# Top-2 choice in two halves, sets spread over the experts, down weights and first x loaded before the last stage

### Which function is being tuned?

```python
x = x + mixture(layernorm(x))          # 4096 tokens of 512, 8 experts, top 2, one shared expert
x = x + wkv(decay, bonus, k=layernorm(x), v=ctx)          # a recurrence over 256 steps, 16 sequences
x = x + rms(ffn(layernorm(x), fp4 gate/up, fp4 down))     # hidden size 1408

def bitlinear(x, w, nw):               # used twice in every expert, and twice in the shared one
    xn = rmsnorm(x, nw)
    xq = round(xn * 127 / max|xn|) * max|xn| / 127
    wq = sign_or_zero(round(w / mean|w|)) * mean|w|
    return xq @ wq
def mlp(x): g, u = split(bitlinear(x, wg)); return bitlinear(silu(g) * u, wd)
# mixture: probs = softmax(rmsnorm(x) @ W_gate); top 2 of 8 experts; each expert takes its
# first 384 tokens; shared expert times sigmoid(x @ W_shared_gate) for every token
# fp4: weight[o, i] = LUT[nibble] * scale[i // 128, o]
```

### Which lines change?

Choice and norms go in halves of 16 tiles (24 and 8 before); the statistics of groups 4 to 7 and both sets of norm factors stand behind the first choice. Only groups 1 and 3 are turned by TensorE, so two more transposed groups are loaded. Three sets instead of five are rounded ahead of the experts' loop (one ahead of the logits' shift, two behind it), the fourth and fifth in iterations -2 and -1; signs of sets 3 and 4 in iterations -1 and 0. All three tiles of an expert's gather share one semaphore. The down words and scales are loaded in iteration 6, the first x group in iteration 7, and VectorE splits the scales and decodes parts 0 and 1 of the down weights at the end of the mixture stage; parts 2, 3 and the tail follow in iterations -3 and -2 of the last stage. Some buffers become shared by both stages (`middle`, `late`).

```diff
-        dve.wait_ge(self.total, m + 1)
+        dve.wait_ge(self.total, m + 1 if m >= self.FRONT else 3 if m < 3 else self.FRONT)
...
-    CHUNKS = ((0, 3 * NT // 4), (3 * NT // 4, NT))
+    CHUNKS = ((0, NT // 2), (NT // 2, NT))
+    TURNED = (1, 3)
...
-        xg = sb("xg", [P, RING, ST, H], F32)
+        held = RING * ST * H
+        xg = p.middle[:, 0:held].rearrange("p (r j h) -> p r j h", r=RING, h=H)
...
-                    if g % 2:
+                    if g in TURNED:
                         return
...
+                    if r == E - 2:
+                        sp.wait_ge(qT_psum, E * ST)
+                        sp.dma_start(dec_d.low, t["d_scale_rows"]).then_inc(w_in, 16)
+                        sp.dma_start(dec_d.words, t["d_words"]).then_inc(w_in, 16)
+                    if r == E - 1:
+                        sp.wait_ge(p.decoded, dec.GATE_UP_STEPS)
+                        sp.dma_start(p.late[:, 0:G * H].rearrange("p (j h) -> p j h", h=H), x_view[:, 0:G, :]).then_inc(p.x_first, 16)
...
                 statistics(2)
                 statistics(3)
-                statistics(4)
-                statistics(5)
                 dve.wait_ge(const, N_CONST)
                 squares_of(0)
                 choose(0)
-                statistics(6)
                 factors_of_norms(0)
-                statistics(7)
+                for g in range(R // 2, R):
+                    statistics(g)
                 squares_of(1)
+                factors_of_norms(1)
                 choose(1)
-                factors_of_norms(1)
...
-                for m in range(sets.FRONT):
-                    sets.dve_round(dve, m, set_total(m))
...
                     dve.wait_ge(gain_up_in[e % 2], 16 * (e // 2 + 1))
+                    dve.wait_ge(gathered[r], 32 * ST * (e // RING + 1))
                     for j in range(ST):
-                        dve.wait_ge(gathered[r][j], 32 * (e // RING + 1))
...
+                sets.dve_round(dve, 0, set_total(0))
                 shift_logits()
+                sets.dve_round(dve, 1, set_total(1))
+                sets.dve_round(dve, 2, set_total(2))
...
-                    if late(r + 5):
-                        dve.wait_ge(q2T_ready, 2 * r + 2)
+                    if r + 5 < sets.N:
+                        wait(dve, q2T_ready, 2 * r + 2)
                         sets.dve_round(dve, r + 5, set_total(r + 5))
...
                 for chunk in chunks:
                     chunk()
+                dve.wait_ge(w_in, 64)
+                dec_d.split(dve, kdec, 1, 5 * H)
+                dec_d.down(dve, kdec, 0)
+                dec_d.down(dve, kdec, 1)
...
-                for m in range(sets.FRONT):
-                    sets.act_sign(act, m)
+                sets.act_sign(act, 0)
+                sets.act_sign(act, 1)
                 probabilities()
+                sets.act_sign(act, 2)
...
-                    if late(r + 4):
+                    if 3 <= r + 4 < sets.N:
                         sets.act_sign(act, r + 4)
...
                 def up(e):
                     pe.wait_ge(sets.ready, 2 * (e + 1))
-                    pe.wait_ge(sets.united, sets.FRONT)
...
                 onehots(1).then_inc(tabled, 1)
+                pe.wait_ge(sets.united, 3)
                 sets.pe_total(pe, 3, set_total(3))
...
+        xr = [p.late[:, 0:G * H].rearrange("p (j h) -> p j h", h=H)]
...
-                load_x(0)
-                sp.dma_start(dec.low, t["d_scale_rows"]).then_inc(p.w_in, 16)
-                sp.dma_start(dec.words, t["d_words"]).then_inc(p.w_in, 16)
...
+                    if i == -3:
+                        dec.down(dve, kdec, 2)
                     if i == -2:
-                        dec.down(dve, kdec, 1)
-                    if i == -1:
-                        dec.down(dve, kdec, 3)
+                        dec.down_tail(dve, kdec, 0)
...
                     if i == -3:
-                        dec.down(dve, kdec, 0)
+                        dec.down(dve, kdec, 3)
                     if i == -2:
-                        dec.down(dve, kdec, 2)
+                        dec.down_tail(dve, kdec, 1)
...
-                        if i == -1 and m == 2:
-                            dec.down_tail(dve, kdec, 0)
-                            dec.down_tail(dve, kdec, 1)
...
-                dve.wait_ge(p.w_in, 64)
-                dec.split(dve, kdec, 1, 5 * H)
```

More of the change, by code:

```diff
@@ L154 @@
     DOWN_STEPS = 3 + 4 * 5 + 8 + 3
+    DOWN_FIRST = 3 + 2 * 5
     def __init__(self, z, p, words, low, high, mag, sgn):
@@ L207, in down_tail, with build_mixture @@
             k(dve.tensor_tensor(self.p.w_d_l[:, 8:11, :], v, blocks(self.low), ALU.mult))
-def build_mixture(nc, z, t, p, sets, dec):
+def build_mixture(nc, z, t, p, sets, dec, dec_d):
     NT, KH, KF, E, F, G, R, H, CAP, ST = z.NT, z.KH, z.KF, z.E, z.F, z.G, z.ROUNDS, z.H, z.CAP, z.ST
@@ L248, in build_mixture @@
         silu = tail[:, 2 * ST * H:2 * ST * H + ST * F].rearrange("p (s f) -> p s f", f=F)
-        gain_up = sb("ex_gain_up", [P, 2, H], F32)
+        gain_up = p.middle[:, held:held + 2 * H].rearrange("p (a h) -> p a h", a=2)
         gain_down = sb("ex_gain_down", [P, 2, F], F32)
@@ L285, in build_mixture @@
         smax = sb("smax", [P, 8, 2], F32)
-        x_in, xT_in = [sem(f"mix_x_in{s}") for s in range(XS)], [sem(f"xT_in{s}") for s in range(XS // 2)]
+        x_in, xT_in = [sem(f"mix_x_in{s}") for s in range(XS)], [sem(f"xT_in{s}") for s in range(XS)]
         w_in, small_in, gate_ready = p.w_in, sem("small_in"), sem("gate_ready")
@@ L301, in build_mixture @@
         gain_down_in = [sem("gain_down_in0"), sem("gain_down_in1")]
-        gathered = [[sem(f"gathered{r}{j}") for j in range(ST)] for r in range(RING)]
+        gathered = [sem(f"gathered{r}") for r in range(RING)]
         gained, f1, fq_ready, den_ready, rounded, qT_psum, qT_ready = (
@@ L314, in build_mixture @@
         bank = lambda b: p.psum[:, b, :]
-        turned_by = lambda g: max(g, 0) // 2 * KH
+        turned_by = lambda g: KH * sum(1 for a in TURNED if a < g)
+        loads_to = lambda g: sum(1 for a in range(g % XS, g + 1, XS) if a not in TURNED)
         x_turns = [p.psum[:, b, :] for b in (4, 5)]
@@ L320, in build_mixture @@
         col_sums = p.psum[:, 6, 0:E1]
-        set_total = lambda m: p.psum[:, (6, 6, 6, 4, 3)[m], 16 + 2 * m:18 + 2 * m] if m < sets.FRONT else p.psum[:, 7, 256:258]
+        set_total = lambda m: p.psum[:, 6, 16 + 2 * m:18 + 2 * m] if m < sets.FRONT else p.psum[:, 7, 256:258]
         inside, through = p.psum[:, 0, 0:NT * E], p.psum[:, 1, 0:NT * E]
@@ L334, in load_x @@
                     sp.dma_start(x_ring[:, s, :, :], x_view[:, g * G:(g + 1) * G, :]).then_inc(x_in[s], 16)
-                    if g % 2:
+                    if g in TURNED:
                         return
                     wait(sp, logits_done, g - XS + 1)
-                    sp.dma_start(xT_ring[:, s, :, :], xT_view[:, :, g * N:(g + 1) * N]).then_inc(xT_in[s // 2], 16)
+                    sp.dma_start(xT_ring[:, s, :, :], xT_view[:, :, g * N:(g + 1) * N]).then_inc(xT_in[s], 16)
                 def store_norms(n):
@@ L446, in gather @@
                             in_offset=bass.IndirectOffsetOnAxis(ap=at, axis=0),
-                            bounds_check=z.TOK - 1, oob_is_err=False).then_inc(gathered[r][j], 16)
+                            bounds_check=z.TOK - 1, oob_is_err=False).then_inc(gathered[r], 16)
                         pool.indirect_dma_start(
@@ L840, in logits @@
                 def logits(g):
-                    if g % 2 == 0:
-                        pe.wait_ge(xT_in[g % XS // 2], 16 * (g // XS + 1))
+                    if g not in TURNED:
+                        pe.wait_ge(xT_in[g % XS], 16 * loads_to(g))
                     wait(pe, rows_copied, g - 1)
                     for k in range(KH):
-                        if g % 2:
+                        if g in TURNED:
                             if k == 0:
@@ L987, in pool_power, with build_finish @@
         pool.tensor_tensor(self.v[:, 1, :], self.v[:, 0, :], half, ALU.pow).then_inc(self.power, 1)
-def build_finish(nc, z, t, p):
+def build_finish(nc, z, t, p, dec):
     G, KH, KI, KF, H, F, T, R = z.G, z.KH, z.KI, z.KF, z.H, z.F, z.T, z.ROUNDS
@@ L1002, in build_finish @@
         sem = p.stage_semaphores()
-        xr = sb("x_ring", [P, SLOTS_X, G, H], F32)
+        xr = [p.late[:, 0:G * H].rearrange("p (j h) -> p j h", h=H)]
+        xr += [sb(f"x_ring{a}", [P, G, H], F32) for a in range(1, SLOTS_X)]
         kt = sb("kt", [P, G, H], F32)
@@ L1016, in build_finish @@
         h = sb("hidden", [P, 2, N], F32)
-        hh = sb("hidden_h", [P, KI, N], F16)
-        hl = sb("hidden_l", [P, KI, N], F16)
+        hh = p.middle[:, 0:KI * N // 2].bitcast(F16).rearrange("p (k n) -> p k n", n=N)
+        hl = p.middle[:, KI * N // 2:].bitcast(F16).rearrange("p (k n) -> p k n", n=N)
         out = h
@@ L1024, in build_finish @@
         qT = sb("shared_qT", [P, G, KH, P], BF16)
```

(27 more changed lines are left out.)

### What does the profiler show before the change?

How to read it: one execution, slowest core, us unless ns; L and a number is a source line. 1 busy time by engine, 2 the same in 40 slices (tenths; PEclk the granted TensorE clock), 3 DMA queues, 4 the chain that set the end, 5 groups by cost and what they waited for, 6 DMA issues and landing times.

```text
span 1206.3 us, 13337 instructions
## 1 busy us (share of the span) xinstructions
PE 943.4 (78%) x4476; PEld 450.4 (37%) x4476; DVE 809.5 (67%) x1487; ACT 595.0 (49%) x995; POOL 312.9 (26%) x288
## 2 busy tenths in 40 slices
PE   5912565513235899989989998998999899999997
PEld 1311232201112444434444443444444345444443
DVE  5498987648898678587667858766785864843111
ACT  1457898634544654555465455546445434442220
POOL 2006664102202133123213312321331232121120
PEclk9955867756656999999999999999999999999999
DMA  9773653161201011200110020012001001000000
GB/s 334 291 145 126 214 183 107 52 227 52 70 18 35 18 36 46 80 13 4 41 65 1 18 79 10 1 38 67 1 18 45 10 1 53 18 1 27 9 1 35
DMA packets 48275, 78.07 MB, mean 65 GB/s; under 512 B 13845, under 2 KB 14997, under 8 KB 48208
## 3 DMA queue, kind: packets, MB, share of 16 engines
q1 hardware_dynamic: 40400, 64.59, 16.2%
q0 software_dynamic: 7808, 12.64, 3.7%
HBM read 72.96 MB, written 14.71 MB: 73 GB/s over the span
## 4 chain that ended last, share of the span: by engine, by line
PE 28%; DVE 23%; ACT 15%; issue 11%; POOL 1%; DMA 1%; DVEq 0%; ACTq 0%; SPq 0%; POOLq 0%
PE psum L1622 5%; PE psum L1620 5%; PE psum L1621 5%; DVE hidden L1225 4%; PE psum L1604 3%; PE psum L1605 3%; PE psum L1607 3%; PE psum L1640 2%; ACT L1449 2%; DVE sum_v L1184 2%; ACT silu L1449 2%; ACT inverse L1432 2%; DVE kt L1192 2%; DVE shared_u L1242 2%; ACT L1432 1%
## 5 line engine op out<-in xcount | busy, mean ns | idle before, releaser
L1604 PE MATMUL psum<-xh,w_gu_h 128*128 128x512 f16 x704 | 272.0, 386 | 44.7 <-DVE hidden L1225 35.4
L1605 PE MATMUL psum<-xlo,w_gu_h 128*128 128x512 f16 x704 | 273.1, 388 | 0.0
L1124 POOL TENSOR_TENSOR hidden_l<-hidden,hidden_h 128x512 f16<-128x512 f32 x88 | 112.8, 1281 | 396.0 <-ACT hidden_h L1453 396.0
L1607 PE MATMUL psum<-xh,w_gu_l 128*128 128x512 f16 x704 | 185.5, 387 | 0.0
L1225 DVE SCALAR_TENSOR_TENSOR hidden<-psum,kd,silu 128x512 f32<-128x512 f32 x88 | 65.5, 744 | 156.4 <-ACT silu L1449 156.4
L1453 ACT ACTIVATE hidden_h<-hidden 128x512 f16<-128x512 f32 x88 | 55.5, 630 | 199.2 <-DVE hidden L1225 199.2
L1620 PE MATMUL psum<-w_d,hidden_h 128*128 128x512 f16 x352 | 133.4, 379 | 0.0
L1621 PE MATMUL psum<-w_d,hidden_h 128*128 128x512 bf16 x352 | 133.4, 379 | 0.0
L1622 PE MATMUL psum<-w_d,hidden_l 128*128 128x512 f16 x352 | 133.4, 379 | 0.0
L1604 PEld LDWEIGHTS psum<-xh,w_gu_h 128*128 128x128 f16 x704 | 69.8, 99 | 136.3 <-DVE hidden L1225 46.4
L1607 PEld LDWEIGHTS psum<-xh,w_gu_l 128*128 128x128 bf16 x704 | 70.5, 100 | 87.8 <-issue 8.5
(11 more groups left out here) (303 smaller groups left out, 1677.6 us busy)
## 6 DMA issues: line engine op xcount, KB each, us to landing
arena<-in_x SPq DMA_DIRECT2D x8, 1024.0 KB, 9.4
x_ring<-in_x SPq DMA_DIRECT2D x8, 1024.0 KB, 6.0
vT<-in_ctx SPq DMA_DIRECT2D x32, 256.0 KB, 3.1
out<-hidden SPq DMA_DIRECT2D x32, 256.0 KB, 2.0
slot_rows<-arena SPq DMA_DIRECT2D x8, 768.0 KB, 3.6
arena<-in_xT SPq DMA_DIRECT2D x4, 1024.0 KB, 10.2
w_d<-in_Wd SPq DMA_DIRECT2D x6, 512.0 KB, 13.7
w_d<-in_Wg SPq DMA_DIRECT2D x2, 1024.0 KB, 8.6
```

The lines of the kernel that those rows point to most:

```text
L1124: pool.tensor_tensor(hl[:, j, :], h[:, j % 2, :], hh[:, j, :], ALU.subtract).then_inc(hl_ready, 1)
L1604: pe.matmul(bank(2 * b + n), p.w_gu_h[:, k, a], xh[:, k, :], start=(k == 0), stop=False)
L1605: pe.matmul(bank(2 * b + n), p.w_gu_h[:, k, a], xlo[:, k, :], start=False, stop=False)
L1607: mm = pe.matmul(bank(2 * b + n), p.w_gu_l[:, k, a], xh[:, k, :], start=False, stop=(k == KH - 1))
```

### How fast was the old version?

| What | us |
|---|---|
| median time | 1210.69 |
| profiled execution | 1208.03 |
| its span | 1206.3 |
| TensorE busy | 943.4 (78%) |
| VectorE busy | 809.5 (67%) |
| ScalarE busy | 595.0 (49%) |
| GpSimd busy | 312.9 (26%) |

### Did it help?

The edit saved 1.1% of the run time.

The changed kernel takes 1196.09 us (median of 4 runs, 1195.63 to 1198.43), the kernel before 1210.74 us (4 runs, 1209.84 to 1211.33): a ratio of 0.9892, 95% interval 0.9875 to 0.9909, or 14.65 us less. The profiled executions have spans of 1206.3 and 1196.7 us.

A forecast was written before the change was run, and what follows sets the result against it. The prediction took the last stage, with TensorE busy almost without a gap from about 385 us, to set the end; starting its first gate and up product earlier saves 6.7 + 6.0 + 1 = 13.7 us, giving 1197.0 us, range 1191.5 to 1202.0 us.

The forecast's parts named there:

- handover: Into the last stage: split and two decode parts fill VectorE's idle time; gain multiplication at 251.1 us, saving 6.7 us.
- front: Choice and start of the experts: position scan 3.6 us earlier, against added wait and rounding; 1 us in sum.
- The last part of the decode: Between low halves of x and shared expert's product: moves into the iteration before, taking 6.0 us off the chain.
- the four groups of statistics behind the first choice: At the front: 10 us of VectorE work that stood in its idle time while waiting for logits.
- position scan: At the front, after the choice: at about 69 us instead of 72.56 us, 3.6 us earlier.
- rounding of the fifth set: Now inside an expert iteration where VectorE is nearly full: costs 2.2 us against the front's lead.
- The joint wait for three gathered tiles: At the experts' gather: costs about 1.3 us against the front's lead.
- the 3.6 us lead: At the front: the position scan comes 3.6 us earlier, and the second expert's gather moves along.

### Why was the prediction right?

The forecast was 1197.0 us in a range of 1191.5 to 1202.0 us; the kernel took 1196.09 us. It was to come from three terms: a shorter handover between the stages, a decode taken off the chain in front of TensorE's first gate and up product, and an earlier front. The main cause of the gain is that the last stage reaches its first gate and up product sooner: with the early loads and the moved down decode alone, and the front as it was, the kernel took 1198.40 us, 11 us less than the 1209.45 us of the kernel before on the same chip. From the last stage's first instruction on VectorE (a memset) to that product it was 139.39 us before and is 128.71 us. From that product on the two profiled executions last equally long, 821.3 and 821.2 us; over all eight profiled kernels this rest is 818.2 to 821.5 us.

The right number is in part luck. The handover and the decode were put at 12.7 us and gave 10.7 us in the pair of traces, since a slower burst of TensorE, which the sum didn't have, took 1.4 us back and both terms were a little smaller; the front was put at 1 us and gave 2.4 us.

**The handover: forecast 6.7 us, measured 6.5 us.** The reasoning was that VectorE waited 6.73 us for words that could be loaded and partly decoded in 11.25 us of idle time ahead of it, and that the normalised first x would then end last. From that memset to the multiplication by the shared expert's gain it went from 12.20 to 5.71 us. One detail was otherwise: VectorE's own third part of the decode, 249.40 to 252.46 us, ended last, 0.2 us behind the normalisation, which began at 249.33 us and took 2.93 us. For this stretch both loads are needed: with only the first x loaded late again it took 8.62 us. At the first gate and up product that was 1.4 us of loss and no longer 2.9 us, and the kernel took 1197.39 us.

**What the sum left out.** From the first gain multiplication to the one of the next group it took 31.62 us in place of 30.17 us, as the shared expert's first 16 products, now 5.3 us earlier, ran at a lower granted clock (the rows stand in the last section). So 5.0 of the 6.5 us were left behind them.

**The last part of the decode: forecast 6.0 us, measured 5.0 us.** It stood between the low halves of x and the shared rows that release TensorE's first gate and up product. Put back there, it made the kernel 1201.08 us, 5.0 us more (6.3 us, if each is compared with the kernel before of its own session), and the stretch from gain product to that product 128.70 us against 123.00 us, 5.7 us more. In the pair of traces the last stretch, from the third group's gain multiplication to that product, is 5.51 us shorter. These figures all lie near the forecast one. The term was taken as the whole length of the decode; once it is gone, short waits (0.36 us ahead of the last low half of x in the chain, for one) take a little of its place.

**The front: forecast 1 us, measured 2.4 us.** The front is the choice in halves, the two further groups that are loaded transposed, and the rounds and signs spread over the experts' iterations. This term was undersized. One reading in it was wrong: the four groups of statistics behind the first choice did not all stand in the idle time ahead of it before, two of them stood behind it already. The sizes of its parts came out: position scan forecast at 69 us, in the trace at 69.08 us; rounding of the fifth set forecast to cost 2.2 us inside an iteration, in the trace the third expert follows the second after 14.39 us where it was 12.26 us. The joint wait for three gathered tiles, 1.3 us in the forecast, stands in the rows too: behind the last tile's arrival there are now three multiplications of 2.08 us together, where one of 0.75 us stood; no run took it away. The forecast booked these costs against the 3.6 us lead. With the front alone changed the kernel took 1207.02 us against 1209.45 us, and with the choice and the turned groups alone put back into the changed kernel 1198.56 us against 1196.09 us, the latter with ranges that overlap. A net loss from the spreading isn't shown: with all five rounds and signs ahead of the experts again the kernel took 1196.60 us, no more than the scatter away. The spreading also lets the second expert start sooner, at 118.61 us in place of 120.40 us.

**Where the lead goes.** Of 5.2 us at the second expert, with the front alone changed, 3.1 us were left at the third, 2.0 us at the fifth and 1.4 us at the last stage's memset. Four profiled kernels have the same program up to the early loads, issued at 221 us (the changed one, and those with the front alone, with the last decode put back, with the first x loaded late): their leads are 3.7 to 5.2 us at the second expert, 1.6 to 3.1 us at the third, 0.0 to 2.0 us at the fifth, and -1.2 to 1.6 us at the memset, where they are no longer alike. So each loses about 2.1 us between second and third expert, which is the set rounded there, and what is left at the end is told by the 2.4 us of the medians and not by one trace. Busy time of the engines in two stretches of the experts, before (columns: stretch, its length, PE busy (x), PEld, DVE, ACT and POOL likewise, granted clock, DMA share, GB/s):

```profile
150.00:165.00 15.00, 9.99 (x38) 4.95 (x38) 14.27 (x35) 14.33 (x27) 10.44 (x9) 0.66 0.53 160
165.00:180.00 15.00, 8.50 (x32) 3.74 (x31) 12.12 (x19) 14.72 (x28) 7.50 (x6) 0.70 0.58 203
```

and after:

```profile
150.00:165.00 15.00, 9.21 (x32) 4.19 (x33) 12.80 (x27) 14.38 (x29) 9.10 (x8) 0.66 0.44 136
165.00:180.00 15.00, 8.24 (x38) 3.98 (x36) 11.51 (x19) 14.41 (x28) 7.11 (x5) 0.77 0.58 197
```

ScalarE is busy for 14.3 to 14.7 of 15 us in both. An engine that is full from then on, and that has the signs of two sets (3.04 us each) more to do on the way, can't turn an earlier arrival into an earlier end. ScalarE's timeline at the rounding for the third expert, before:

```profile
137.20 1.95 ACT L727 ACTIVATE xg<-xg,ex_factors 128x512 f32<-128x512 f32 x3 [1.52 <-DVE ex_factors L665]
```

and after:

```profile
134.72 3.04 ACT L147 ACTIVATE arena<-arena,set_minus_round 128x2048 bf16<-128x2048 f32 x2
137.66 1.94 ACT L740 ACTIVATE middle<-middle,ex_factors 128x512 f32<-128x512 f32 x3
```

Before, it waited 1.52 us for VectorE; after, a sign stands directly ahead, it doesn't wait, and it starts 0.46 us later although the front was 3.5 us earlier. That ScalarE sets the pace there is argued from these rows; no run took its work away. And it isn't the whole of it: with the front as it was and no lead at all (the early loads and the moved decode alone) the stretch from the third to the fifth expert took 28.26 us, where it was 26.77 us before. There ScalarE waited 1.09 us for TensorE, whose twelve transposes took 2.77 us in place of 1.47 us.

**What stays open.** The sum was 13.7 us, and the difference of the medians is 14.65 us in one session; against the 1209.45 us of another session it would be 13.4 us. The kernel before ran from 1207.63 to 1214.27 us over the two later sessions, so the last microsecond isn't explained by any of the terms. Nor is it settled why the experts end up to 2.8 us apart in executions of programs that are alike up to there (the last stage's memset at 246.79 and 244.02 us). In the last stage one such difference can be named. From the first gate activation of the seventh group to that of the eighth it is 97.5 to 97.7 us in six of the eight profiled kernels and 95.8 us in two (the last decode put back; the first x loaded late). Between 1040 and 1075 us the granted clock of TensorE was 0.95 in each of these six and 1.00 in the two. So one fall of the clock late in the last stage, which some executions have and some haven't, goes with about 1.8 us.

### What carries over to other kernels?

Where one stage ends in idle time and the next starts with a wait for a load and its decoding, load in the former and decode in its idle time; look then for the next load that would end last (here the first x, 2.9 of the 6.5 us at the handover, though only 1.4 us further down), and move both. Work that may stand in several iterations of a filling pipeline belongs where its engine waits for another, not between a producer and the release of the bounding engine: the same 6 us of decode cost 5.0 us in one place, and half of it stood in 4.26 us of idle time in the other. A lead at the start of a stage need not reach its end: of 3.7 to 5.2 us at the second expert the medians show 2.4 us. A stretch that ends with a short burst of TensorE after a wait should be compared up to the next event behind the burst, since a lower clock can take a part of the gain back. And compare two kernels stretch by stretch, from event to event, as the ends of two profiled executions were 9.6 us apart where the medians were 14.65 us apart.

### What did the runs show of the hardware?

The shared expert's first 16 products took longer when they came earlier. In the chain that ended last, before:

```profile
266.96 1.98 PE psum L1632 x16
268.94 4.11 PE psum L1640 x16
```

and after:

```profile
261.66 1.98 PE psum L1635 x16
263.65 5.52 PE psum L1643 x16
```

The granted clock over these products was 0.87 of full speed in the one case (268.9 to 273.1 us) and 0.64 in the other (263.6 to 269.2 us), a mean over the half level of 1.2 GHz and the full one of 2.4 GHz; TensorE had been idle for 26.12 and 20.03 us before the transposes ahead of them. This took 1.4 us back from the handover's gain, in the stretch from gain product to gain product of the next group (30.17 us before, 31.62 us after). It is no chance of one pair: the 16 products took 4.11 and 4.00 us in the two kernels with the late loads (idle before the transposes 26.12 and 26.40 us), and 4.83 to 5.66 us in the six with the early words (idle 19.61 to 22.90 us). Why the shorter wait goes with the lower clock, no run shows.

The opposite happened at the first gate and up product. After 2.97 us of idle time the first six ran at once at the full clock, one product starting 0.21 to 0.22 us after another; then the clock fell:

```profile
376.79 0.61 PE L1607 MATMUL psum<-xh,w_gu_h 128*128 128x512 f16 x1
```

From there to about 380 us they started 0.41 to 0.43 us apart. After 9.24 us of idle time, in the kernel before, they started 0.38 and then 0.43 us apart from the first one on. The length of the idle time doesn't settle it: with only the first x loaded late, after 3.28 us of idle time, the first products ran slowly as well:

```profile
374.15 0.59 PE L1604 MATMUL psum<-xh,w_gu_h 128*128 128x512 f16 x1 [3.28 <-DVE shared_u L1272]
374.53 0.63 PE L1605 MATMUL psum<-xlo,w_gu_h 128*128 128x512 f16 x1
```

The Trainium skill, page "TensorE: Matmul & The Clock Gate", section "Wait — 56ns, not 53.3ns?", gives 426.7 and 215.7 ns from start to start for 512 columns at the two levels; with 0.43 and 0.22 us the trace agrees. The faster start at the first gate and up product brought nothing here: the second step of that path, ScalarE's first gate activation, came 10.29 us after the first product in both (395.27 and 385.79 us), as ScalarE wasn't waiting for TensorE.
